# Graph attention with layer norm: the last tile's rows of x copied into PSUM by ScalarE, and two waits of the early stages moved

## The diff under test

In the last tile, ScalarE copies the last 128 rows of x into that tile's PSUM bank, after its last split of the probabilities, and all 24 products of the tile are added onto them. The identity matrix, its making on GpSimd and ScalarE, the two identity products, and the split of the rows into `_hi` and `_lo` are gone. In the projection's T4 product, TensorE waits for one block of xt at a time, where it needs it, and no longer for both blocks ahead of the product. In the first of the 4 groups, ScalarE casts the first T4 operand before it stores E, and VectorE adds C22 before it masks C11; the later groups keep their order.

```diff
@@ q_product
                 hi, lo = a_operand(r)
                 for k in range(KH):
+                    if c == 0 and r == T4:
+
+                        pe.wait_ge(xt_split, KT + k + 1)
                     if c == 0 and r in (T1, T2, T3, R22):
...
                 q_product(q22_ps, T2, c, True, q_p6_done)
-            pe.wait_ge(xt_split, KT + KH)
             for c in range(KH):
                 q_product(q_t3_ps, T4, c, True, q_t3_done)
...
@@ TensorE, last stage
                 if n == MT - 1:
 
-                    pe.wait_ge(identity_made, 1)
-                    pe.wait_ge(x_hi_done, 1)
-                    pe.matmul(mix_ps[n], identity[:, :], x_hi, start=True, stop=False)
-                    pe.wait_ge(x_split, 1)
-                    pe.matmul(mix_ps[n], identity[:, :], x_lo, start=False, stop=False)
+                    pe.wait_ge(last_rows_placed, 1)
                 for m in range(MT):
...
                     mm = passes(mix_ps[n], (p_hi[:, n % 2, m, :], p_lo[:, n % 2, m, :]),
-                                (v_hi[:, m, :], v_lo[:, m, :]), m == 0 and n < MT - 1, m == MT - 1)
+                                (v_hi[:, m, :], v_lo[:, m, :]), m == 0 and n < MT - 1, m == MT - 1,
+                                n == MT - 1)
                 mm.then_inc(mixed, 1)
...
@@ ScalarE
             store_p5(0)
+            split_b(T4, 0)
             store_e(0)
-            split_b(T4, 0)
             split_b(T4, 1)
...
             for n in range(1, MT):
-                if n == 3:
-                    act.wait_ge(diagonal_cut, 1)
-                    nc.scalar.copy(identity[:, :], diagonal[:, :]).then_inc(identity_made, 1)
+                split_p(n)
                 if n == MT - 1:
 
-                    act.wait_ge(v_done, MT)
+                    act.wait_ge(summed, n - MIX + 1)
                     act.wait_ge(rows_loaded[n % XS], DMA * (MT // XS))
-                    nc.scalar.copy(x_hi, rows[:, n % XS, :]).then_inc(x_hi_done, 1)
-                split_p(n)
+                    nc.scalar.copy(mix_ps[n], rows[:, n % XS, :]).then_inc(last_rows_placed, 1)
...
@@ VectorE
+                if i == 0:
+
+                    form_c22(i)
                 dve.wait_ge(c11_done, i + 1)
                 dve.wait_ge(graph_loaded[0], DMA * (i + 1))
                 mask(upper, half(0), group_ps[i][0], c11_masked)
-                form_c22(i)
+                if i > 0:
+                    form_c22(i)
                 form_c12(i)
...
             for n in range(MT):
-                if n + 2 == MT - 1:
-                    dve.wait_ge(x_hi_done, 1)
-                    nc.vector.tensor_tensor(x_lo, rows[:, (MT - 1) % XS, :], x_hi.bitcast(F32),
-                                            ALU.subtract).then_inc(x_split, 1)
                 if n + 2 < MT:
...
@@ GpSimd
-            nc.gpsimd.memset(diagonal[:, :], 1.0).then_inc(ones_set, 1)
-            pool.wait_ge(ones_set, 1)
-            nc.gpsimd.affine_select(diagonal[:, :], diagonal[:, :], pattern=[[-1, P]], compare_op=ALU.is_equal,
-                                    fill=0.0, base=0, channel_multiplier=1).then_inc(diagonal_cut, 1)
```

More of the change, by code:

```diff
@@ L100, in graph_attention_layernorm @@
         primer = sb("primer", [P, 1], F32)
-        diagonal = sb("diagonal", [P, P], F32)
-        identity = sb("identity", [P, P], F32R)
         ps = ctx.enter_context(nc.psum_tensor("ps", [P, 8, BANK], F32))
@@ L181, in graph_attention_layernorm @@
         p_split = sem("p_split")
[L182 to L186, removed]
+        last_rows_placed = sem("last_rows_placed")
         mixed = sem("mixed")
@@ L199, in graph_attention_layernorm @@
         right_normed = sem("right_normed")
-        x_hi, x_lo = xt_hi[:, 0, 0:D], xt_lo[:, 0, 0:D]
         def half(h):
```

## The program it belongs to

```python
def _layernorm(x, axis=-1, eps=1e-05):
    m = jnp.mean(x, axis=axis, keepdims=True)
    v = jnp.var(x, axis=axis, keepdims=True)
    return (x - m) / jnp.sqrt(v + eps)

def _L0_gnn_ref(feature, graph, weight, wq, wk):
    output = jnp.einsum('bni,io->bno', feature, weight)
    q = jnp.einsum('bni,io->bno', feature, wq)
    k = jnp.einsum('bni,io->bno', feature, wk)
    alpha = jnp.einsum('bno,bmo->bnm', q, k)
    alpha = jnp.maximum(alpha, 0.0) * (graph != 0).astype(alpha.dtype)
    alpha = jax.nn.softmax(alpha, axis=1)
    return jnp.einsum('bnm,bmo->bno', alpha, output)

x = _layernorm(x + _L0_gnn_ref(x, adj, weight, wq, wk), axis=-1)
```

## Baseline

| | before |
|---|---|
| median of 3 runs | 149.66 us (149.54 to 150.91) |
| the profiled execution | 150.95 us, span of the slowest core 149.4 us |
| spans of the 8 cores | 147.7 to 149.4 us |
| TensorE (PE) busy | 142.5 us, 95% of the span |
| VectorE (DVE) busy | 98.0 us, 66% |
| ScalarE (ACT) busy | 65.1 us, 44% |
| GpSimd (POOL) busy | 13.9 us, 9% |
| chain that ended last | PE 93%, DVE 2%, issue 2%, ACT 1% |
| TensorE's waits | 1.5 us at the first instruction (for GpSimd), 0.3 us once later (for VectorE, L877) |

### One profiled run, no edit

The page is one execution under the profiler, slowest core; times in us unless marked ns, Lnnn a source line. Parts: engine busy times, 40 slices in busy tenths (PEclk is TensorE's granted clock), DMA queues, the critical chain, the costliest instruction groups (busy, mean ns, idle before and its releaser), DMA issues.

```text
span 149.4 us, 2180 instructions; the slowest of 8 cores (147.7 to 149.4 us)
## 1 busy us (share of the span) xinstructions
PE 142.5 (95%) x640; PEld 117.5 (79%) x640; DVE 98.0 (66%) x163; ACT 65.1 (44%) x109; POOL 13.9 (9%) x38
## 2 busy tenths in 40 slices
PE   6999999999999999999999999999999999999960
PEld 6988888887788888688888888878888888888840
DVE  0466478679999996794856947988337427538422
ACT  3344693679966535037153372893320220221001
POOL 2000000000000000000000000000041441340621
PEclk9999888899999999999999999999999999999996
DMA  2999993000000440049670440000002433221021
GB/s 78 230 259 173 293 237 141 2 0 0 0 0 4 114 167 0 2 140 245 196 247 19 140 140 7 0 0 0 0 0 72 140 75 102 109 70 70 32 111 72
DMA packets 6636, 13.77 MB, mean 92 GB/s; under 512 B 736, under 2 KB 1248, under 8 KB 6624
## 3 DMA queue, kind: packets, MB, share of 16 engines
q1 hardware_dynamic: 6480, 13.50, 31.7%
q10 hardware_dynamic: 144, 0.13, 0.3%
HBM read 11.53 MB, written 2.10 MB: 91 GB/s over the span
## 4 chain that ended last, share of the span: by engine, by line
PE 93%; DVE 2%; issue 2%; ACT 1%; POOL 0%; DVEq 0%; ACTq 0%; POOLq 0%
PE ps L331 27%; PE ps L333 27%; PE ps L332 27%; PE ps L347 4%; PE ps L354 2%; PE ps L381 2%; PE ps L357 2%; DVE b_lo L869 1%; PE ps L395 1%; PE ps L388 1%; PE ps L400 1%; DVE stats L931 0%; DVE probs L877 0%; DVE xt_raw L1068 0%; ACT b_hi L593 0%
## 5 line engine op out<-in xcount | busy, mean ns | idle before, releaser
L331 PE MATMUL ps<-b_hi 128*128 128x512 f32 x64 | 25.0, 391 | 0.0
L333 PE MATMUL ps<-b_hi,b_lo 128*128 128x512 f32 x64 | 24.9, 389 | 0.0
L332 PE MATMUL ps<-b_lo,b_hi 128*128 128x512 f32 x64 | 24.9, 389 | 0.0
L897 DVE TENSOR_TENSOR b_lo<-probs,b_hi 128x1024 fp32r<-128x1024 f32 x8 | 9.8, 1224 | 13.6 <-ACT b_hi L655 13.6
L655 ACT CAST b_hi<-probs 128x1024 fp32r<-128x1024 f32 x8 | 8.4, 1050 | 21.0 <-PE ps L333 20.9
L331 PEld LDWEIGHTS ps<-b_hi 128*128 128x128 f32 x64 | 12.0, 188 | 2.8 <-issue 0.3
L333 PEld LDWEIGHTS ps<-b_hi,b_lo 128*128 128x128 f32 x64 | 12.0, 188 | 2.6
L332 PEld LDWEIGHTS ps<-b_lo,b_hi 128*128 128x128 f32 x64 | 12.0, 188 | 2.4
L331 PE MATMUL ps<-w_hi,xt_hi 128*128 128x512 f32 x32 | 13.0, 406 | 0.0
L333 PE MATMUL ps<-w_hi,xt_lo 128*128 128x512 f32 x32 | 13.0, 406 | 0.0
L332 PE MATMUL ps<-w_lo,xt_hi 128*128 128x512 f32 x32 | 13.0, 406 | 0.0
(11 more groups left out here) (125 smaller groups left out, 276.7 us busy)
## 6 DMA issues: line engine op xcount, KB each, us to landing
xt_raw<-adj_t SPq DMA_DIRECT2D x8, 512.0 KB, 3.7
xt_raw<-x_t SPq DMA_DIRECT2D x8, 256.0 KB, 11.7
xt_raw<-x SPq DMA_DIRECT2D x8, 256.0 KB, 3.7
out<-xt_raw SPq DMA_DIRECT2D x8, 256.0 KB, 2.0
probs<-wk_t SPq DMA_DIRECT2D x4, 256.0 KB, 5.4
probs<-w SPq DMA_DIRECT2D x4, 256.0 KB, 10.8
probs<-wq_t SPq DMA_DIRECT2D x2, 256.0 KB, 6.9
probs<-wq_t SPq DMA_DIRECT2D x3, 128.0 KB, 5.4
```

What stands on the lines that cost most here:

```text
L331: pe.matmul(dst, left[0], right[0], start=first, stop=False, skip_group_check=onto)
L332: pe.matmul(dst, left[0], right[1], start=False, stop=False, skip_group_check=onto)
L333: return pe.matmul(dst, left[1], right[0], start=False, stop=last, skip_group_check=onto)
L897: nc.vector.tensor_tensor(p_lo[:, n % 2, :, :], probs[:, :, tile(n)], p_hi[:, n % 2, :, :].bitcast(F32), ALU.subtract).then_inc(p_split, 1)
```

## Measured

Faster: a run takes 0.82% less time than it did.

| | before | after |
|---|---|---|
| median of 10 runs | 149.60 us (149.30 to 150.91) | 148.39 us (148.13 to 149.30) |
| ratio after to before | | 0.9918, 95% interval 0.9892 to 0.9944 |
| the profiled execution | 150.95 us, span 149.4 us | 148.13 us, span 146.6 us |
| spans of the 8 cores | 147.7 to 149.4 us | 145.9 to 146.6 us |
| TensorE busy | 142.5 us, 640 instructions | 138.8 us, 638 instructions |

The kernel is 1.21 us faster (0.84 to 1.62 by the interval). The two profiled spans differ by 2.8 us, more than the times do, and the windows by stage say why. Here are the stretches from 10 to 30 us, first of the kernel before (core 0), then of the kernel after (core 6); behind the length of each stretch stand the busy time and the number of instructions of each engine, then TensorE's granted clock, the DMA share and GB/s.

A forecast was written before the change was run, and what follows sets the result against it. The prediction took TensorE, busy 95% of the span, to bound the kernel, so only removed products and holes count: 0.21 + 0.45 + 0.46 = 1.12 us, from 149.66 to 148.55 us, range 148.1 to 149.2.

The forecast's parts named there:

- The last tile: Last tile: two of TensorE's products go, 0.23 us each, with nothing between them and their neighbours; 0.46 us saved.
- ScalarE's copy, said to be early enough: Last tile: ScalarE's copy of the rows comes after its last split of p, near 135, and is wanted at 138.2.
- The end of the first group of scores: First group: with C22 first, TensorE is released near 61.0, before its sequence is ready at 61.17; 0.45 us saved.
- Both moves there: First group: C22's sum starts where the mask did, T4's cast fits between two stores; 0.45 us counted in all.
- The T4 product of the projection: Projection's T4 product: waiting only for the first xt split removes a delay of 0.21 us beyond TensorE's pace; 0.21 us saved.
- The condition that TensorE stays the limit behind each hole: Whole kernel: the 1.12 us sum holds if TensorE, busy 95% of the span, stays the limit behind each hole.
- 0.1 us of slack in the second group: Second group: VectorE's additions lead TensorE by only 0.1 us, but shift with it.
- The way to slower: First group: the moved cast waits for its T4 sum, T3 block starts some 0.6 us late; about 150.0 us.
- One rival explanation: Early stage: its clock makes most of the difference, the change is worth well under 1 us; no chance given.

## Looking back

### Why the prediction was nearly right, and where its terms were off

The kernel went from 149.60 to 148.39 us, a ratio of 0.9918 (0.9892 to 0.9944). The main cause is that TensorE, which is busy 95% of the time, has less work and fewer holes: two products fewer in the last tile, and two places where it no longer waits for VectorE. Measured from the starts of its products in both traces, on all 8 cores, the three places give 0.51, 0.53 and 0.30 us, and 0.04 us is given back. The prediction named these three places and no other. Its forecast was 148.55 us; its sum was 1.12 us, the stages give 1.29 us and the times 1.21 us. (149.66 less 1.12 is 148.54; the start, 149.66, is the median of three runs, and ten gave 149.60.) That the sum is so near the times is in part luck: its terms together were 0.22 us too small, and the times show 0.08 us less than the stages, which is inside their interval.

- **The last tile, said to save 0.46 us for two products of 0.23 us.** The last stage, the products of the probabilities with V, fell from 43.90 to 43.39 us. With this part alone it took 43.40 us and the kernel 148.71 us, a ratio of 0.9965 (0.9942 to 0.9988). The rest, 0.05 us, is in the pace around the start of the tile: eleven starts there, from the first identity product on, were 0.2315 us apart on average in the four kernels with the identity products, and 0.2266 us in the two without. That this comes of the extra waits there is argued, not tested. ScalarE's copy, said to be early enough, ends 3.65 us before it is wanted.
- **The end of the first group of scores, said to save 0.45 us.** The place was right and the term too small: from TensorE's T3 block to the second group's T1 block, the stretch took 6.00 us before and 5.47 us after, 0.53 us less. The hole was counted from the start of the product ahead of it to the start of the product behind it (0.68 us, less the pace of 0.23 us). But the next product, too, started late, 0.31 us behind the first one after the hole in place of 0.23 us. So a hole costs 0.08 us more than it shows: 0.45 + 0.08 = 0.53 us. These are lines of before (core 0): VectorE's splits ahead of its mask, TensorE's last product ahead of the hole, and its second one behind it; the first one behind it starts at 61.62.

```profile
58.55 1.29 DVE L869 TENSOR_TENSOR b_lo<-probs,b_hi 128x512 fp32r<-128x512 f32 x2 [1.38 <-ACT b_hi L593]
...
60.94 0.39 PE L333 MATMUL ps<-b_hi,s_lo 128*128 128x512 f32 x1
...
61.93 0.39 PE L332 MATMUL ps<-b_lo,xt_hi 128*128 128x512 f32 x1
```

- **Both moves there were counted as one.** VectorE had three things to do in a row: the splits of T4, which end at 59.84 above because they wait for ScalarE's cast; the mask, which takes the block C11 of the scores and the graph; and C22, the addition of a stored partial sum that TensorE's T4 block waits for. Tried singly, each move closes the hole: with C22 ahead of the mask alone the stretch took 5.47 us in place of 6.00 (ratio of the time 0.9960, 0.9935 to 0.9985), and with the T4 cast ahead of the store of E alone 5.47 us as well (in a single run of 149.31 us, whose slowest core was held 0.7 us in an early stage). The hole had one cause, VectorE's mask standing between T4's late splits and C22's sum. Either the mask goes behind, or the splits end early enough (58.12 in that run) for the mask and the sum to be done, at 59.71, before TensorE comes to its T4 block at 60.04. In the change, the second move adds nothing to the first that these runs show.
- **The T4 product of the projection, said to save 0.21 us.** It saved 0.30 us in its own stage, the T2 and T4 products (5.84 us before, 5.54 after); 0.08 us of that is again the late second product, 0.31 us behind the first at that hole, too. This was the step with the largest error for its size. The line of before (core 0), behind a first product at 39.28:

```profile
39.59 0.40 PE L332 MATMUL ps<-xt_lo,b_hi 128*128 128x512 f32 x1
```

- **The condition that TensorE stays the limit behind each hole.** This held but for one place. With T4's wait alone changed, the first blocks of the first group took 5.49 us in place of 5.44: TensorE comes 0.3 us earlier to a split that VectorE, busy 9.4 of the 10 us from 40 to 50 us in the trace of before, finishes only 0.1 us sooner. The net of this part is 0.26 us by the stages; its single run of 148.77 us is no measure of that. The prediction reckoned with 0.1 us of slack in the second group and did not look at this one; the slack in the second group held, and the stretches between the three places stayed at 46.43 us before and 46.44 after.
- **The way to slower** (the moved cast holds up the store of E and the T3 block) did not come: with the cast moved alone, the first group's first blocks took 5.44 us, as before, and its end 5.47 us.

One rival explanation was that the gain comes from TensorE's clock, since the profiled execution of before had a granted clock of 0.89 and 0.82 between 10 and 30 us and that of after 1.00. This goes with the larger difference of the two profiled spans, 2.8 us: 1.3 us of it is in the stages and 1.5 us ahead of them. It does not account for the times: in a second comparison, where each of the 19 runs of the kernel before had a mean granted clock of 0.989 or more on every core, it took 149.26 us, and the two parts timed against it there were faster by 0.35% (0.12 to 0.58) and 0.40% (0.15 to 0.65), beside 0.34% and 0.36% by their stages. The kernel with the whole change was not timed there. What lowered the clock in that one execution is open, and so is why the kernel before took 0.34 us more in the first comparison; all four kernels with one part of the change had 1.00 there on all 8 cores, and three of them have the program of before unchanged in that stretch.

### What to carry to other kernels

- Where one engine is busy nearly all the time, add up its missing work and its holes at full price, and read a hole from the starts of three products, not two: the second one behind the hole is late as well (here 0.08 us each time). Read so, one hole is left behind the projection in the kernel after: at the first product of the last stage the starts are 0.33 and 0.31 us apart, 0.18 us more than the pace.
- Before two moves are made against one wait, ask which of them is enough; here either was, and the trace of before had the numbers for it.
- A wait for several results ahead of a loop can be taken piece by piece at the use, but look for the next result of the engine that had been late: here 0.05 of 0.31 us was lost again there.
- Compare traces stage by stage where the granted clock is equal, not by their spans.

### What the runs showed of the hardware

Where nothing holds it, TensorE loads the weights of the next product while the current one runs; at a wait it doesn't. This is the timeline of TensorE's weight loads and products at the hole that stays when T4's wait alone is changed (core 3):

```profile
58.48 0.19 PEld L333 LDWEIGHTS ps<-b_hi,s_lo 128*128 128x128 f32 x1
59.36 0.19 PEld L331 LDWEIGHTS ps<-b_hi,xt_hi 128*128 128x128 f32 x1 [0.69 <-issue]
59.47 0.19 PEld L332 LDWEIGHTS ps<-b_lo,xt_hi 128*128 128x128 f32 x1
```

```profile
58.71 0.39 PE L333 MATMUL ps<-b_hi,s_lo 128*128 128x512 f32 x1
59.39 0.47 PE L331 MATMUL ps<-b_hi,xt_hi 128*128 128x512 f32 x1 [0.30 <-DVE probs L879]
59.70 0.40 PE L332 MATMUL ps<-b_lo,xt_hi 128*128 128x512 f32 x1
```

The load of L333's weights at 58.48 starts 0.23 us ahead of its product at 58.71. Behind the wait, the load at 59.36 starts only 0.03 us ahead of its product, which then lasts 0.47 us in place of 0.39, and the next starts 0.31 us later. The 0.08 us is the same in both numbers, though the end of a product is modelled and its start is not. The Trainium skill, "TensorE: Matmul & The Clock Gate", section "Architectural detail: the array is 16× 32×32, not 1× 128×128", says that TensorE can pull weight loads ahead of products in flight; the trace agrees where there is no wait, by the 0.23 us above.

How late the load is goes with how late the next product is. In the six traces, of both kernels and the four with one part of the change, from the projection's T4 product on, 104 products have a load that starts 0.03 us ahead of them, and the next product follows after 0.31 us, whether the starts in front were some 0.33, 0.44 or 0.69 us apart. For 13 products with a load 0.08 to 0.10 us ahead, the next follows after 0.24 to 0.26 us; with a load 0.22 us ahead or more it follows after 0.23 us, but for the 72 next products that a hole held. No run moves the load by itself, so that the load is the cause is read from this order and not tested.

Tile 3 was the last to be summed in the bank of the last tile. The Trainium skill, "PSUM — Partial Sum Buffer", section "The four PSUM rules", says that a product without the start flag adds to what ScalarE wrote only where an earlier product has left its mark in the bank, and writes over it elsewhere. By that rule the copy can stand in for the first, starting product of the last tile; no row of these runs shows that mark, so who carries this over should look at what used the bank before.
